# The last layer of a two-layer language-model tower on one Trainium2 core: residual and norm moved into the next pass of maxima, routing split in two, first experts ahead of it

## The chip, the core and the metric

The kernel runs on one core of a Trainium2 chip. A core has a matrix engine (TensorE, PE in the profile; PEld is its weight load), three engines for element-wise work (VectorE or DVE, ScalarE or ACT, GpSimd or POOL), a queue engine (SyncE, SP) that here only issues transfers, on-chip memory in 128 partitions, and eight banks B[0] to B[7] of 128 x 512 float32 in which TensorE leaves its results. The engines run their own instruction lists in order and wait for each other on semaphores: `wait_ge(s[x], n)` holds an engine's list until x has been raised n times. The metric is the device time of one launch in microseconds (us). Before the change three runs gave 902.59, 904.42 and 905.0: median 904.42 us.

## The reference

2048 tokens of width 128. Token embedding, then twice an attention block and a feed-forward block, each with a layer norm ahead and a residual. The change touches only the last of these four blocks and the seam to it:

```python
# L1_attn: 8 heads of width 16, windows of 64 tokens, 512 tokens (a chunk) = 8 windows
scores = local + gate_h * global_bias           # local: q k^T * scale + bias, in each window
thresh = top_k(scores, k_keep)[0][..., -1:]     # k_keep = 44 of 64: the 20 smallest are dropped
attn = softmax(where(scores >= thresh, scores, -1e9))
h = h + (attn @ v) @ w_out + b_out
# L1_ffn, on the layer norm f of h
h_shared = silu(a) * b                          # [a, b] = f @ shared_in_w.T
h_expert = silu(a2) * b2                        # [a2, b2] = f @ expert_in_w.T, one for all experts
group = argmax(f @ group_gate_w.T)              # one of 2 groups, then softmax over its 4 experts,
comb = top-2 of it, normalized                  # and a weight per token and expert
out = h_shared @ shared_out_w.T + b + cnt @ expert_out_bias + sum_e comb[:, e] * (h_expert @ expert_out_weight[e].T)
```

All is float32. Every token goes through all eight expert matrices; the weights comb, mostly zero, are applied to the results.

## The kernel before, in words

Tokens are worked on in 16 tiles of 128, four tiles to a chunk, four chunks c = 0 to 3. There is no planner: each engine's list is written out by hand, and its order is the order of the calls at the end of its block. The first 600 us (embedding, first layer) are not changed.

**Ahead of the loop.** POOL gathers the first layer's results, VectorE adds them and takes the norm of chunk after chunk (L914, helper `normed`). TensorE runs `busy(12)` (24 filler instructions at L1537, `busy(n)` only keeps TensorE working on the identity), then `tokens_over(c)` (sums at L1799, transposes at L1411), `queries_keys(0)` (L1818), `window_scores(0)` (L1856), `queries_keys(1)`; then from the means of all tokens, L1891 and L1900, a bias tile is made on VectorE (L1249 to L1260), which the loop needs.

**The loop**, pass c. VectorE: turns scores into negated scores (L1300, four pieces); their minima (L1308); 32 windows' eight smallest by `max` (L1312), their replacement (L1317), the next eight (L1320), replacement (L1323), the next eight (L1326); this gives the threshold, and L1331 the mask `kept`. Between them stand `window_out(c-1)` (L1275, L1276: divides the attended sums, raises `o_ready`), `residual3` (L1284: adds the projection to the residual H, then `stats` L905, L908) and `normed5` (L914). In pass c it was `residual3(c-2)` and `normed5(c-2)` behind the minima, and `window_out(c-1)` behind the third maxima. POOL: `distance(c)` (L529), `keep(c)` (L544), which raises `p1_ready`; in pass 3 VectorE does keep's product itself (L1338, "the last product"). ScalarE: the exponential `exp_out` (L813), copies of banks (`qk_out` L803, `v_out` L808, L841, L854). TensorE for chunk c: transposes of the weights of attention (L1411), sums over values (L1927, raises `ov_done`), then `queries_keys(c+2)`, `window_values(c+2)` (L1830, L1840), `window_scores(c+2)`; then transposes of window_out's result (`t7_done`), ScalarE's copy of it (L854), and the projection (L1951, L1952, raises `pr_done`). In iteration 2 `channels(0)`, `channels(1)` and the eight gates of chunks 0 and 1 (L1875, L1876, `gates_in`) stood between.

**The tail.** After the loop: residual and norm of chunks 2 and 3, channels(2) and (3) (transposes of the norm, which ScalarE scales, `normed_out`), the routing matmuls for all 16 tiles (L1964), some 30 small VectorE operations on all tiles at once (L1348 to L1375, with helpers at L1144 to L1157 and one exponential on ScalarE, L860), transposes of its result (L1971), which ScalarE copies (L864, `cT`). The gates of chunks 2 and 3 and four calls of `busy` lie beside it. A gate on ScalarE is a Silu (L822) and a copy (L825), and POOL multiplies the two (`gated`, L537). Then chunk by chunk: 12 shared matmuls (L1986, L1987), 4 tiles of experts (L1996: 8 instructions of 128 x 512 a tile), while VectorE weights each tile's eight results (L1394, L1397) and stores the sums (L1402, L1403). SP loads the expert weights `w_ex` into V once `ov_done` is 4 (L382).

## Time and profile before

| | |
|---|---|
| median of 3 runs | 904.42 us (902.59 to 905.0) |
| the profiled execution | 902.81 us, span 901.0 us |
| PE, busy over the span | 776.2 us (86%) |
| DVE | 670.3 us (74%) |
| ACT | 454.7 us (50%) |
| POOL | 211.0 us (23%) |
| mean granted TensorE clock | 0.882 |
| chain that ended last | PE 62%, DVE 25%, ACT 4%, POOL 4%, issue 3%, DMA 2% |

The span runs from the first to the last instruction, in one profiled execution; times in the rows count from its start.
### The profile page before, as it was taken

What the parts mean: (1) busy time and instruction counts of PE and PEld (TensorE: products, weight loads), DVE (VectorE), ACT (ScalarE), POOL (GpSimd) and SP (SyncE); (2) the same over time, 40 slices, a digit from 0 to 9 for tenths busy, and PEclk for the clock granted to TensorE, in tenths of its full rate; (3) what the DMA queues carried; (4) which work ended last, traced back from release to release, by engine and by line L of the source; (5) the groups of instructions that cost most, each with busy time, mean ns of one, the idle gap of its engine ahead of it and who ended that gap; (6) DMA issues with size and microseconds to landing.
All of it is one profiled execution on the core that took longest, in us unless ns stands there. A gap on an engine that the chain in (4) does not pass through costs nothing.

```text
span 901.0 us, 16543 instructions
## 1 busy us (share of the span) xinstructions
PE 776.2 (86%) x6047; PEld 440.6 (49%) x6047; DVE 670.3 (74%) x2157; ACT 454.7 (50%) x890; POOL 211.0 (23%) x241
## 2 busy tenths in 40 slices
PE   5787989999999999999999749948248869999997
PEld 5553435333343333334335649836245644775553
DVE  6895489999999999999931734344999999362665
ACT  1474631888888888888896107712212325132000
POOL 6843120011113113111311240071132244122000
PEclk9998975899999999999999669968656757889999
DMA  3520113321111111111130031110000000100000
GB/s 117 126 37 0 44 38 61 55 68 51 47 48 48 49 47 48 27 29 26 28 80 28 12 103 30 40 44 4 2 1 1 2 1 1 48 1 0 13 12 24
DMA packets 31873, 32.43 MB, mean 36 GB/s; under 512 B 9440, under 2 KB 23536, under 8 KB 31088
## 3 DMA queue, kind: packets, MB, share of 16 engines
q1 hardware_dynamic: 30256, 28.22, 12.7%
q0 software_dynamic: 1536, 3.15, 1.2%
q8 instruction: 48, 0.79, 0.4%
q14 instruction: 33, 0.27, 0.1%
HBM read 16.74 MB, written 5.37 MB: 25 GB/s over the span
## 4 chain that ended last, share of the span: by engine, by line
PE 62%; DVE 25%; ACT 4%; POOL 4%; issue 3%; DMA 2%; SPq 0%; ACTq 0%; DVEq 0%; POOLq 0%
PE banks L1635 14%; PE banks L1622 11%; PE banks L1521 7%; PE banks L1996 6%; DVE s_mq L1014 4%; DVE s_normed L1317 3%; DVE s_normed L1323 3%; PE banks L1537 3%; PE banks L1765 2%; PE banks L1774 2%; PE banks L1411 2%; DVE s_w_rwkv L1312 2%; DVE s_w_rwkv L1320 2%; DVE s_w_rwkv L1326 2%; POOL slots_in L514 2%
## 5 line engine op out<-in xcount | busy, mean ns | idle before, releaser
L1014 DVE TENSOR_REDUCE s_mq<-banks 128x1 f32<-128x512 f32 x512 | 314.2, 681 | 11.5 <-PE banks L1521 9.5
L746 ACT ACTIVATE s_probs<-banks 128x512 f32<-128x512 f32 x344 | 186.9, 596 | 47.7 <-PE banks L1622 29.6
L1521 PE MATMUL banks<-s_kstack,s_qmax 64*128 64x512 f32 x512 | 196.6, 475 | 5.1 <-DVE s_mq L1014 4.4
L1622 PE MATMUL banks<-s_qexp,s_kstack 64*128 64x512 f32 x512 | 186.7, 453 | 0.0
L1622 PEld LDWEIGHTS banks<-s_qexp,s_kstack 64*128 64x128 f32 x512 | 77.4, 187 | 102.0 <-ACT s_probs L746 59.2
L1635 PE MATMUL banks<-s_probs,s_vals 128*32 128x256 f32 x1376 | 110.6, 394 | 1.6 <-ACT s_scratch L722 0.4
L746 ACT ACTIVATE s_scratch<-banks 128x512 f32<-128x512 f32 x168 | 91.3, 596 | 13.7 <-PE banks L1622 4.9
L1537 PE MATMUL banks<-s_ident 128*128 128x128 f32 x422 | 64.9, 321 | 36.8 <-DMA s_vals<-slots_out,s_slot 13.5
L1521 PEld LDWEIGHTS banks<-s_kstack,s_qmax 64*128 64x128 f32 x512 | 80.7, 194 | 21.3 <-DVE s_mq L1014 17.3
L1537 PEld LDWEIGHTS banks<-s_ident 128*128 128x128 f32 x422 | 62.4, 235 | 40.4 <-issue 26.5
L1411 PE MATMUL banks<-s_ident,s_scratch 128*128 128x128 f32 x160 | 30.8, 346 | 47.8 <-POOL s_scratch L544 28.8
L481 POOL TENSOR_TENSOR s_oden<-s_scratch,s_minusone 128x8 f32<-128x8 f32 x15 | 24.7, 1645 | 183.4 <-ACT s_scratch L733 183.4
L1635 PEld LDWEIGHTS banks<-s_probs,s_vals 128*32 128x32 f32 x1376 | 27.6, 108 | 61.1 <-ACT s_probs L746 39.2
L1996 PE MATMUL banks<-s_vals,s_scratch 128*128 128x512 f32 x128 | 56.0, 595 | 0.0
L1635 PE MATMUL banks<-s_scratch,s_vals 128*32 128x256 f32 x672 | 53.7, 391 | 0.7
L1411 PEld LDWEIGHTS banks<-s_ident,s_scratch 128*128 128x128 f32 x160 | 23.2, 177 | 56.7 <-POOL s_scratch L544 29.0
L1996 PEld LDWEIGHTS banks<-s_vals,s_scratch 128*128 128x128 f32 x128 | 24.0, 190 | 29.2 <-issue 28.7
L841 ACT ACTIVATE s_probs<-banks 128x512 f32<-128x512 f32 x16 | 9.3, 597 | 52.2 <-PE banks L1411 52.2
L544 POOL TENSOR_TENSOR s_scratch<-s_scratch 128x2048 f32<-128x2048 f32 x3 | 13.5, 4512 | 75.1 <-DVE s_scratch L1331 75.1
L537 POOL TENSOR_TENSOR s_scratch<-s_scratch,s_probs 128x512 f32<-128x512 f32 x16 | 21.9, 1367 | 38.3 <-ACT s_probs L825 38.3
L519 POOL DMA_INDIRECT s_vals<-slots_out,s_slot x16 | 15.5, 970 | 58.5 <-DMA slots_out<-s_scratch 54.1
L1394 DVE TENSOR_SCALAR s_scratch<-banks,s_cw 128x128 f32<-128x128 f32 x32 | 9.7, 346 | 24.4 <-PE banks L1996 24.4
(294 smaller groups left out, 1228.7 us busy)
## 6 DMA issues: line engine op xcount, KB each, us to landing
s_scratch<-in_moe_w SPq DMA_DIRECT2D x16, 256.0 KB, 3.0
slots_in<-in_zrow SPq DMA_DIRECT2D x16, 92.0 KB
slots_out<-s_scratch SPq DMA_DIRECT2D x11, 128.0 KB, 1.8
s_scratch<-in_pe SPq DMA_DIRECT2D x1, 1024.0 KB, 5.0
s_kstack<-s_fill SPq DMA_DIRECT2D x2, 512.0 KB, 9.4
s_qmax<-s_qhi SPq DMA_DIRECT2D x16, 64.0 KB, 1.9
s_qmax<-s_qlo SPq DMA_DIRECT2D x32, 32.0 KB, 2.0
s_qmax<-s_qhi SPq DMA_DIRECT2D x32, 32.0 KB, 2.0
```

The costliest lines, as they stand in the source:

```text
L481: step(pool.tensor_tensor(den, o[:, :, :, HD], mone[:, :].rearrange("p (t h) -> p t h", h=2), ALU.pow))
L537: pool.tensor_tensor(sl, sl, PB[:, k * CT:(k + 1) * CT], ALU.mult).then_inc(s["hsw_ready"], 1)
L746: act.activation(prob(m)[:, h, :], ring(score_slot(u, k, h)), ACT.Exp, scale=HD ** -0.5).then_inc(s["ring_out"], 1)
L1014: dve.tensor_reduce(mq[:, u % 2, 2 * t + h, kq:kq + 1], mbank(m), AX.X, ALU.max).then_inc(s["mxr_done"], 1)
L1317: did(dve.match_replace(W[:, r, :], t8[:, 0, r, :], ns[:, r, :], NEG))
L1323: did(dve.match_replace(W[:, r, :], t8[:, 1, r, :], W[:, r, :], NEG))
L1411: ins = pe.transpose(dst[:, t * P:(t + 1) * P], src(t), ID[:, :])
L1521: pe.matmul(mbank(m), QM[u % 2][head_rows(h), t * P:(t + 1) * P], KST[head_rows(h), u % PAIRS, kq * CT:(kq + 1) * CT], start=True, stop=Tr ...
L1537: pe.matmul(B[7][:, 0:P], ID[:, :], ID[:, :], start=True, stop=True)
L1622: pe.matmul(ring(r), KST[head_rows(h), u % PAIRS, k * P:(k + 1) * P], QE[u % 2][head_rows(h), :], start=True, stop=True, tile_position=(64 ...
L1635: ins = pe.matmul(B[6][g:g + 32, 0:CT // 2].rearrange("p (a n) -> p a n", n=P), valh(k, 2 * j + h), tiles, start=k == 0, stop=k == TILES - ...
L1996: ins = pe.matmul(B[b0 + half], S[c][:, (2 + k) * CT + t * P:(2 + k) * CT + (t + 1) * P], wex[:, k, half * CT:(half + 1) * CT], start=k == ...
```

## The change

In the loop, VectorE does `window_out(c-1)` behind the first replacement, `residual3(c-1)` behind the second, and `normed5(c-1)` at the end of pass c. TensorE issues `window_scores(c+2)` behind the projection of chunk c, and the gates of chunk 0 in iteration 1, those of chunk 1 in iteration 2, with banks given by `gate_bank`. The gates' second halves go to QHI in place of PB (`probs`). After the loop's last product, the routing runs for the 12 tiles of chunks 0 to 2 (`LATE0`) at once, and for the 4 tiles of chunk 3 (`LATE1`) behind chunk 0's experts. `experts(0, 0)` stands ahead of the last projection, `experts(0, 1)` ahead of the transposed weights; the gates of chunk 3 lie between the tiles of chunk 1. The shared matmuls move from ahead of a chunk's four tiles to between its third and fourth. The expert weights are loaded into QLO, right behind the load of the first layer's slots. `queries_keys(1)` moves behind `window_values(0)`, and all later fillers go but for one of 12 instructions. Semaphore counts are adapted. Not shown: `routed`, which is the routing's list as it was, over the tiles `ts`; `experts`, `shared`, `experts_out`, whose instructions are those of before, with bank 2 for even tiles and 6 for odd.

```diff
+NORM_BANK = (6, 0, 0, 5)
+LATE0, LATE1 = slice(0, 3 * TPC), slice(3 * TPC, TILES)
+def gate_bank(c, k):
+    return ((6, 4), (2, 0), (0, 4), (0, 0))[c][k % 2]
...
+    sp.wait_ge(s["wc_ready"], 1)
+    sp.dma_start(QLO[:, :].bitcast(f32), A["w_ex"]).then_inc(s["wex_in"], 16)
     for j in range(0, XT, 2):
         n = min(2, XT - j)
         sp.wait_ge(s["acc_ready"], j + n)
         sp.dma_start(ysv[:, j:j + n, :], ytile(j, n).rearrange("p (j d) -> p j d", d=D)).then_inc(s["ys_out"], 16)
-    sp.wait_ge(s["ov_done"], CHUNKS)
-    sp.dma_start(V[:, 0:2 * E1 * D], A["w_ex"]).then_inc(s["wex_in"], 16)
...
-    distance(0)
-    keep(0)
-    distance(1)
-    keep(1)
-    distance(2)
-    rstd(5, 0, True)
-    keep(2)
-    distance(3)
-    rstd(5, 1, True)
-    gated(0)
+    for c in range(CHUNKS):
+        distance(c)
+        if c == CHUNKS - 1:
+            gated(0)
+        if c >= 1:
+            rstd(5, c - 1, True)
+        if c < CHUNKS - 1:
+            keep(c)
     gated(1)
-    rstd(5, 2, True)
-    rstd(5, 3, True)
+    rstd(5, CHUNKS - 1, True)
     gated(2)
     gated(3)
     def normed_out(c):
...
+    def route_exp(ready, ts):
+        act.wait_ge(s["gs_ready"], ready)
+        act.activation(gt[1][:, ts, 0:EG], gt[0][:, ts, 0:EG], ACT.Exp).then_inc(s["gs_ready"], 1)
+    def weights_out(banks, c0, done):
+        act.wait_ge(s["cn_done"], done)
+        for k, b in enumerate(banks):
+            ins = act.activation(cT[:, ch(c0 + k)], B[b][0:E1, :], ACT.Copy)
+        ins.then_inc(s["cn_ready"], 1)
     tokens_out(0)
     qk_out(0)
     tokens_out(1)
-    qk_out(1)
     tokens_out(2)
     act.wait_ge(s["xs_done"], 1)
...
     v_out(0)
+    qk_out(1)
     v_out(1)
     exp_out(0)
...
         if c == 2:
-            normed_out(0)
             normed_out(1)
-            gates_out(0)
             gates_out(1)
         act.wait_ge(s["t7_done"], c + 1)
         act.activation(S[5][:, ch(c)], B[4], ACT.Copy).then_inc(s["oT_ready"], 1)
-    normed_out(2)
+        if c == 1:
+            normed_out(0)
+            gates_out(0)
+        if c == 2:
+            normed_out(2)
+            route_exp(3, LATE0)
+    gates_out(2)
+    weights_out((0, 1, 5), 0, 1)
     normed_out(3)
-    act.wait_ge(s["gs_ready"], 3)
-    act.activation(gt[1][:, :, 0:EG], gt[0][:, :, 0:EG], ACT.Exp).then_inc(s["gs_ready"], 1)
-    gates_out(2)
-    act.wait_ge(s["cn_done"], 1)
-    for k in range(4):
-        ins = act.activation(cT[:, ch(k)], B[4 + k][0:E1, :], ACT.Copy)
-    ins.then_inc(s["cn_ready"], 1)
+    route_exp(5, LATE1)
     gates_out(3)
+    weights_out((5,), 3, 2)
...
-        if c >= 2:
-            residual3(c - 2)
         for r in range(32):
             did(dve.max(t8[:, 0, r, :], ns[:, r, :]))
-        if c >= 2:
-            normed5(c - 2)
         settle()
         for r in range(32):
             did(dve.match_replace(W[:, r, :], t8[:, 0, r, :], ns[:, r, :], NEG))
+        if c >= 1:
+            window_out(c - 1)
         for r in range(32):
             settle(31)
...
             did(dve.match_replace(W[:, r, :], t8[:, 1, r, :], W[:, r, :], NEG))
+        if c >= 1:
+            residual3(c - 1)
         for r in range(32):
             settle(31)
             did(dve.max(t8[:, 2, r, :], W[:, r, :]))
         settle()
-        if c >= 1:
-            window_out(c - 1)
         dve.wait_ge(s["e_in"], c + 1)
         kept = dve.tensor_tensor(ns, ns, t8[:, 2, :, DROP - 16:DROP - 15].to_broadcast([P, 32, WS]), ALU.is_le)
...
             dve.tensor_tensor(ex, ex, ns, ALU.mult).then_inc(s["p1_ready"], 1)
-    residual3(CHUNKS - 2)
+        if c >= 1:
+            normed5(c - 1)
+    def routed(ts, bank, turn):
+        n = ts.stop - ts.start
+        dve.wait_ge(s["g2_done"], turn)
+        g2 = B[bank][:, 0:n * (2 + E1)].rearrange("p (t e) -> p t e", e=2 + E1)
...
+        ins.then_inc(s["c2_ready"], 1)
+        dve.wait_ge(s["c2_ready"], turn)
...
+    def shared_out(c):
+        step(dve.tensor_tensor(H[:, tl(c), :], H[:, tl(c), :], rows_over("shb", TPC), ALU.add))
+        dve.wait_ge(s["sh_done"], c + 1)
+        dve.tensor_tensor(H[:, tl(c), :], H[:, tl(c), :], bt4(4), ALU.add).then_inc(s["xev_ready"], 1)
+        dve.wait_ge(s["xev_ready"], UNITS + c + 1)
+    routed(LATE0, 1, 1)
     window_out(CHUNKS - 1)
     residual3(CHUNKS - 1)
-    normed5(2)
-    normed5(3)
...
     for c in range(CHUNKS):
-        dve.wait_ge(s["sh_done"], c + 1)
-        step(dve.tensor_tensor(H[:, tl(c), :], H[:, tl(c), :], rows_over("shb", TPC), ALU.add))
...
+        experts_out(c, 0)
+        experts_out(c, 1)
+        if c == 0:
+            normed5(CHUNKS - 1)
+        experts_out(c, 2)
+        shared_out(c)
+        experts_out(c, 3)
         step(dve.tensor_tensor(OA, OA, OBB, ALU.add))
         dve.tensor_tensor(H[:, tl(c), :], H[:, tl(c), :], OA, ALU.add).then_inc(s["fin_ready"], 1)
+        dve.wait_ge(s["fin_ready"], c + 1)
+        if c == 0:
+            routed(LATE1, 5, 2)
...
+    def gate_in(c, k):
+        pe.wait_ge(s["fT_ready"], c + 1)
+        m, half = divmod(k, 2)
+        if c == CHUNKS - 1:
+            pe.wait_ge(s["gb_copied"], 4 * c + k)
+        elif 4 * c + k >= 2:
+            pe.wait_ge(s["gb_copied"], 4 * c + k - 1)
+        x = S[5][:, ch(c)]
+        b0 = gate_bank(c, k)
+        pe.matmul(B[b0], win[:, m, half * P:(half + 1) * P], x, start=True, stop=True)
+        pe.matmul(B[b0 + 1], win[:, m, H1 + half * P:H1 + (half + 1) * P], x, start=True,
+                  stop=True).then_inc(s["in_done"], 1)
+    def routes_in(c0, c1, bank):
...
-    busy(12)
+    busy(6)
     tokens_over(0)
     queries_keys(0)
+    tokens_over(1)
     window_scores(0)
-    tokens_over(1)
-    queries_keys(1)
     tokens_over(2)
     tokens_over(3)
     pe.wait_ge(s["xm_ready"], 1)
-    pe.wait_ge(s["qk_ready"], 8)
+    pe.wait_ge(s["qk_ready"], 4)
     for k in range(4):
         ins = pe.matmul(B[4][:, k * WS:(k + 1) * WS], wl[:, k * P:(k + 1) * P], xm[:, :], start=True, stop=True)
...
     window_values(0)
+    queries_keys(1)
     window_values(1)
     window_scores(1)
     for c in range(CHUNKS):
         if c == CHUNKS - 1:
-            busy(12)
+            channels(2)
+            for _ in range(6):
+                pe.matmul(B[2][:, 0:P], ID[:, :], ID[:, :], start=True, stop=True)
+            pe.wait_ge(s["fT_ready"], 3)
+            routes_in(0, 3, 1)
+        if c == 2:
+            pe.wait_ge(s["gb_copied"], 4)
         pe.wait_ge(s["p1_ready"], c + 1)
         for k in range(4):
...
             window_values(c + 2)
-            window_scores(c + 2)
         if c == 2:
             pe.wait_ge(s["ns_ready"], 4 * CHUNKS)
-            channels(0)
             channels(1)
-            gates_in(0)
-            gates_in(1)
+            for k in range(4):
+                gate_in(1, k)
         if c == CHUNKS - 1:
-            for _ in range(5):
-                pe.matmul(B[4][:, 0:P], ID[:, :], ID[:, :], start=True, stop=True)
+            pe.wait_ge(s["wex_in"], 16)
+            experts(0, 0)
         pe.wait_ge(s["o_ready"], c + 1)
         if c + 2 < CHUNKS:
...
         ins.then_inc(s["pr_done"], 1)
-    pe.wait_ge(s["gb_copied"], 8)
-    busy(12)
-    channels(2)
+        if c + 2 < CHUNKS:
+            window_scores(c + 2)
+        if c == 1:
+            channels(0)
+            gate_in(0, 0)
+            pe.wait_ge(s["h3_ready"], 2)
+            for k in range(1, 4):
+                gate_in(0, k)
+    pe.wait_ge(s["gs_ready"], 3)
+    gate_in(2, 0)
+    pe.wait_ge(s["h3_ready"], CHUNKS)
+    for k in range(1, 4):
+        gate_in(2, k)
+    experts(0, 1)
+    pe.wait_ge(s["c2_ready"], 1)
+    pe.wait_ge(s["gb_copied"], 12)
+    weights_over(0, 0)
+    weights_over(1, 1)
+    weights_over(2, 5).then_inc(s["cn_done"], 1)
+    experts(0, 2)
+    pe.wait_ge(s["cn_ready"], 1)
+    shared(0)
     channels(3)
-    busy(4)
+    experts(0, 3)
     pe.wait_ge(s["fT_ready"], CHUNKS)
-    pe.wait_ge(s["h3_ready"], CHUNKS)
-    for t in range(TILES):
...
+    routes_in(3, 4, 5)
+    gate_in(3, 0)
+    experts(1, 0)
+    gate_in(3, 1)
+    experts(1, 1)
+    gate_in(3, 2)
+    experts(1, 2)
+    shared(1)
+    gate_in(3, 3)
+    experts(1, 3)
+    pe.wait_ge(s["c2_ready"], 2)
+    weights_over(3, 5).then_inc(s["cn_done"], 1)
+    for c in range(2, CHUNKS):
+        experts(c, 0)
+        experts(c, 1)
+        experts(c, 2)
+        if c == CHUNKS - 1:
+            pe.wait_ge(s["cn_ready"], 2)
+        shared(c)
+        experts(c, 3)
```

## Rows read from the trace of the kernel before

**Rows 1.** The page: granted TensorE clock in tenths, 40 equal slices.
```profile
PEclk9998975899999999999999669968656757889999
```

**Rows 2.** Chain of waits, last layer's loop: start us, us, engine, output, line.
```profile
628.34 2.50 DVE s_scratch L1300 x4
...
660.11 2.49 DVE s_scratch L1300 x4
...
675.30 4.05 DVE s_w_rwkv L1320 x32
...
685.56 4.07 DVE s_w_rwkv L1326 x32
```

**Rows 3.** Timeline, TensorE then ScalarE, pass c=1: start, us, work [idle before].
```profile
669.29 6.64 PE L1927 MATMUL banks<-s_vals,s_probs 64*64 64x32 f32 x128 [0.69 <-ACT s_probs L841]
675.86 6.34 PE L1818 MATMUL banks<-s_scratch,s_w_l 128*128 128x512 f32 x8
...
692.85 0.80 PE L1951 MATMUL banks<-s_w_l,s_scratch 128*128 128x128 f32 x2 [0.69 <-ACT s_scratch L854]
...
698.64 3.52 PE L1411 MATMUL banks<-s_ident,s_scratch 128*128 128x128 f32 x16
...
684.76 1.90 ACT L813 ACTIVATE s_scratch<-s_scratch 128x2048 f32<-128x2048 f32 x1
```

**Rows 4.** Timeline, VectorE, pass c=3: residual, maxima, last product.
```profile
735.47 0.69 DVE L1284 TENSOR_TENSOR s_resid<-s_resid,banks 128x512 f32<-128x512 f32 x1 [0.84 <-PE banks L1952]
...
737.39 4.12 DVE L1312 MAX8 s_w_rwkv<-s_scratch 128x8 f32<-128x64 f32 x32
...
766.87 3.24 DVE L1338 TENSOR_TENSOR s_scratch<-s_scratch 128x2048 f32<-128x2048 f32 x1
```

**Rows 5.** Timeline, TensorE then VectorE, ahead of the loop.
```profile
597.11 5.49 PE L1537 MATMUL banks<-s_ident 128*128 128x128 f32 x24 [13.50 <-DMA s_vals<-slots_out,s_slot]
...
623.85 1.08 PE L1891 MATMUL banks<-s_xm,s_w_l 128*128 128x64 f32 x8
...
614.35 1.11 DVE L914 TENSOR_SCALAR s_normed<-s_resid,s_mv,s_ra 128x128 f32<-128x128 f32 x4 [0.47 <-POOL s_ra L425]
```

**Rows 6.** Timeline, TensorE, from the gates in the loop to the routing's end.
```profile
747.04 2.08 PE L1875 MATMUL banks<-s_scratch,s_w_in 128*128 128x512 f32 x2 [0.87 <-ACT s_scratch L817]
...
756.91 1.02 PE L1875 MATMUL banks<-s_scratch,s_w_in 128*128 128x512 f32 x2
...
765.84 0.49 PE L1951 MATMUL banks<-s_w_l,s_scratch 128*128 128x128 f32 x2 [0.69 <-ACT s_scratch L854]
...
769.16 4.57 PE L1537 MATMUL banks<-s_ident 128*128 128x128 f32 x24
...
776.69 3.80 PE L1927 MATMUL banks<-s_vals,s_probs 64*64 64x32 f32 x128 [0.69 <-ACT s_probs L841]
...
788.33 5.49 PE L1537 MATMUL banks<-s_ident 128*128 128x128 f32 x24
...
795.88 3.74 PE L1964 MATMUL banks<-s_w_g,s_scratch 128*128 128x10 f32 x32 [0.21 <-ACT s_scratch L817]
...
812.52 1.91 PE L1971 MATMUL banks<-s_ident,s_gt 128*8 128x128 f32 x16 [1.65 <-DVE s_cw L1375]
```

**Rows 7.** Timeline, VectorE then ScalarE, the routing.
```profile
799.65 0.19 DVE L1348 TENSOR_TENSOR s_gt<-banks,s_rows 128x32 f32<-128x32 f32 x1 [6.68 <-PE banks L1964]
...
802.29 1.28 ACT L822 ACT_TABLE_LOAD   x1
```

**Rows 8.** Chain of waits: first and second of four chunks of experts.
```profile
826.76 13.93 PE banks L1996 x32
844.72 13.93 PE banks L1996 x32
```

**Rows 9.** A window: PE, PEld, DVE, ACT, POOL busy, PEclk, DMA.
```profile
786.00:788.00 2.00, 2.00 (x10) 1.43 (x8) 0.00 (x0) 0.00 (x0) 0.00 (x0) 0.76 0.00 0
```

**Rows 10.** DMA issues: the expert weights, KB, us to landing.
```profile
s_vals<-in_w_ex SPq DMA_DIRECT2D x1, 1024.0 KB, 5.1
```

232 lines of the change are left out of this document (106 added, 126 removed).

## The prediction

> **What bounds the kernel now.** I read the page's clock line first, then the chain of waits, then the timeline of each engine from 597 us on, since the diff touches nothing of weight ahead of that. The clock line has its low digits in slices 27 to 36 [rows 1]: there TensorE works in bursts, at 1.2 GHz much of the time. From 628.34 us the chain runs through VectorE (the loop of four passes of maxima) [rows 2]; the loop's last product for chunk 3 ends it near 770.0 us (766.87 + 3.2) [rows 4]. From there the chain is TensorE's, with VectorE's routing between: projection, routing, gates, and then 16 tiles of experts, each chunk 17.96 us (844.72 - 826.76) [rows 8]. Of these, 13.93 are the four tiles of experts (3.48 each) and 4.0 the shared matmuls. The change lives in three stretches: ahead of the loop (to 628.34), the loop (628.34 to 770.0, 141.7 us), the tail (770.0 to the last expert matmul, at 826.76 + 3 x 17.96 + 13.93 = 894.6; 124.6 us). I sum each against the profiled execution: 902.8 us, span 901.0. The median of the runs is 904.4, so 1.6 above it.
>
> **Ahead of the loop: about 4.2 us less.** Twelve filler transposes' worth go (busy(12) to busy(6): 24 instructions take 5.49 us, so 2.7) [rows 5], of which chunk 0 gains only some 1.8 us, as its norm is late next. The queries and keys of chunk 1 leave the path: 8 matmuls behind tokens_over(1). What is late next is the norm of chunks 2 and 3: the last one ends at 614.35 + 1.11 = 615.46 [rows 5]. Chunk 2's norm is ready near 613.9; at half clock tokens_over(2) takes 2.7 us, the sums of tokens_over(3) 1.6 and its transposes 1.1, so the matmuls of L1891 start at 619.3 instead of 623.85 [rows 5]. They come 4.5 us before the loop (628.34 - 623.85) [rows 2, 5]. Allowing 0.3 for half clock in them, the loop starts at 624.1: -4.2 (bounds -5.6 with the clock up early, -2.6 with it down all through). The moved queries and keys then lie under pass 0 (31.8 us, 660.11 - 628.34) [rows 2], where TensorE is idle for over 20 us.
>
> **The loop: about 13.7 us more.** VectorE's work per pass only moves; what decides is whether its inputs are there. Call a pass's start (first L1300) zero.
> In pass 1, VectorE ends the first replacement at 15.2 (675.30 - 660.11) [rows 2]. window_out(0) now stands there, and needs the sums L1927: 669.29 + 6.64 = 675.93, so 15.8 [rows 3]. Wait 0.7 with the semaphore. It takes 1.3 us, the next maxima and replacement 10.3 (685.56 - 675.30) [rows 2]; VectorE is at residual3(0) at 27.4. That waits for the projection pr_done(0). TensorE has, after the sums, queries_keys(2) and window_values(2), until 684.2 (24.1); then the transposes wait for v_out(2), and their copy on ScalarE is queued behind exp_out(1), 684.76 + 1.90 = 686.66 [rows 3], so the copy ends at 27.2. The projection's 16 matmuls take 5.8 us at half clock (692.85 to 698.64) [rows 3] and 3.3 at full (765.84 to 769.16) [rows 6]. It ends between 30.6 and 33.1; I take 4.4 us for it, 31.7. VectorE waits 3.2 to 5.7, say 4.3 us, where before it waited 0.84 one pass later [rows 4], twice: -1.7 in all. Behind the waiting VectorE stand the third maxima, kept, and the norm, and behind those POOL's keep and all of TensorE's next chunk; nothing overtakes.
> Pass 2 is the same with the sums 1.1 us earlier (kept is done before the norm): TensorE's sums end at 14.7, no wait at window_out(1); projection ends at 30.5, VectorE arrives at 26.7: wait 3.8 (2.7 to 5.3).
> Pass 3: scores of chunk 3, channels(0) and the four gates of chunk 0 now stand ahead of the transposes. Four gates took 9.9 us when they began at half clock (747.04 to 756.91) [rows 6], 6.9 at full. Starting 4 us before the pass they end near 5.4 to 6.5, so the sums near 15.1: a wait of at most 0.6 at window_out(2). After them come channels(1) and the gates of chunk 1 (6.9 to 9.9), then copy and projection: 28.8 to 32, VectorE arrives at 26.7. Wait 2 to 5.5; I take 4.3.
> Residual and stats of chunk 2 enter before the last product: 1.95 us (735.47 to 737.39) [rows 4]. Sum: 0.7 + 4.3 + 3.8 + 4.3 - 1.7 + 1.95 = 13.4, with 0.3 for window_out(2) 13.7. Bounds: 8.9 with the shortest waits, 18 with the longest.
>
> **The tail: about 5.3 us less.** By stretches of before (profile) and after.
> (a) From the last product to the sums L1927: before 6.7 us (770.0 to 776.69) [rows 6]. Now: normed5(2) 1.1, channels(2) 0.7 to 1.1, filler 1.4 to 2.7, the 24 routing matmuls of 12 tiles. 32 took 3.6 (795.88 to 799.47), so 2.7 full, 4.8 half [rows 6]. Then VectorE's first steps, the exponential (from 799.65 to 802.27) [rows 7], for ScalarE's copies of chunk 3's transposed attention weights are now queued behind route_exp; and 2.5 us of those copies and transposes. Sum 11.2 to 15; I take 13.1: +6.4.
> (b) L1927 then starts after a thin stretch: 3.8 before [rows 6], 6.64 at half clock [rows 3]; half-way 5.2: +1.4.
> (c) The filler behind it (2.3) becomes experts(0,0), useful work: 3.5 full and 7.0 half, so 5.2.
> (d) The first routing (12.9 us, 799.65 to 812.52) [rows 6, 7] now ends at about the same time as the sums, under them. The filler, channels and routing matmuls of 788.33 to 799.47 (11.1 us) [rows 6] shrink to 1.7 for chunk 3, and the 4.7 us of filler and wait ahead of 812.52 go, as experts(0,1) needs no weights.
> (e) Second routing: VectorE starts it when chunk 0 is done; ScalarE's gates_out(3) stands behind route_exp(5), and gate_in(3,1) waits for it. VectorE needs 3.7 us to finish chunk 0 behind the last tile's matmuls, 2.2 to the exponential, ScalarE 0.3 for it, 1.28 for the table load [rows 7] and 1.1 for two activations; TensorE has 1.0 of routing, 1.7 of gate_in(3,0) and 3.5 of experts(1,0) to put against it: 8.6 - 6.1 = a stall of 2.5 us. Then experts(1,2) waits some 1.1 for VectorE, which has been 9 us in the routing. Bounds 0 and 6.
> Adding up after: 13.1 + 5.2 + 5.2 + 1.4 (transposes, copy) + 3.4 (projection) + 8.6 (gates of 2) + 15 x 3.48 (experts) + 16.1 (shared) + 6.9 (gates of 3) + 3.6 (weights, channels, routing of 3) + 3.6 (stalls) = 119.3 against 124.6: -5.3. Bounds: 108.9 with every clock full and no stall (-15.7), 125 with (a) at its end, the sums at 6.6, a half-clock first tile and 6 us of stalls.
> What follows the last matmul is as before.
>
> **The weights' transfer** moves from the tail to behind the slots' loads on SP. It takes 5.1 us for 1 MB [rows 10]; the next thing behind it on the queue is a write at 546.2 us, and it can go at 535. Cost 0, at most 5.1 if it delays the slots. POOL's gates move ahead of its rstd; on time by 2 us or more, 0.
>
> **Two rules of the Trainium skill, weighed.** In the trace the Silu table load begins at 802.29, 0.02 us after the exponential, and takes 1.28 us, with the next activation right behind [rows 7]. The Trainium skill, "ScalarE: Activation LUTs", section "What ACT_TABLE_LOAD costs", puts a switch at about 2.66 us, as a drain is added; by it the stall in (e) would be 1.4 us longer. The row decides here.
> In a window where TensorE was busy all 2.00 us its granted clock was 0.76, on the way down to half [rows 9]: it was in the projection, and fell without idling. The Trainium skill, "TensorE: Matmul & The Clock Gate", Part 1, says the default is throttled and "activity releases the throttle"; by it a tail with no idle stretch would stay at 2.4 GHz, which is the first rival below.
>
> **Sum.** -4.2 + 13.7 - 5.3 = +4.2 us: 902.8 + 4.2 = 907.0 on the profiled execution. The runs' median lies 1.6 above that execution and its lowest run 0.2 below it; I put the new median at 907.5.
>
> **Rivals.**
> 1. The clock stays up. Projection 3.3 us in every pass, gates 6.9, expert tiles at once at full. Loop +8.9, ahead -4.2, tail -11.6 (108.9 plus 1.9 for half of (a)'s spread and 2.2 of stalls): -6.9, 895.9 profiled, about 896.5. For it: far fewer idle stretches in the tail. Against it: projection and small 64-row sums pulled the clock down before [rows 3, 9], and they stay. This is the other side: with the shortest waits it is faster by 0.3% from a tail saving of 7.4 us on (8.9 - 4.2 - 7.4 = -2.7).
> 2. Half clock all through: loop +18, ahead -2.6, tail -2.6: +12.8, 915.6. For it: the loop's TensorE bursts are each preceded by 9 us or more of idling. Against: the 128 x 512 matmuls brought it up each time.
> 3. The early experts pay for the waits. Loop +11, ahead -4.2, tail -7: 0, between -2.7 and +2.7 about 904. For it: each wait of the loop holds VectorE, while the tail is TensorE's, so their errors are not tied. Against it: it needs the waits short and the tail's stalls as well.
> 4. The weights' transfer delays the slots: forecast plus up to 5.1, 912.
>
> **Chances.** Forecast 0.45, rival 1 0.25, rival 2 0.1, rival 3 0.17, rival 4 0.03. No change is within 0.3% (2.7 us), about what a measurement of this kernel tells from none: 901.7 to 907.1. The forecast's own spread (903 to 912) straddles its upper edge: a quarter of it counts as same, with rival 3's half. Faster 0.29, same 0.21, slower 0.50. Range 895 to 914: rival 1 in, the end of rival 2 out.
>
> **What would show it.** Right: VectorE idle 3 to 5 us ahead of L1284 in passes 1, 2 and 3, released by the projection; the loop 150 us or longer; sums of chunk 3 starting 12 us or more after the last product; experts(0,0) ahead of the projection. Wrong: no idle ahead of the residual (copies not queued behind the exponential), a tail under 112 us, or a clock at full in the projections. Experts for chunk 2 and 3 should still take 17.9 us each.

## The result: 911.27 us against 903.84, slower by 0.84%

The changed kernel took 911.27 us (median of 6 runs, 909.2 to 912.15). The kernel before, run beside it, took 903.84 (6 runs, 900.97 to 905.0). The ratio is 1.0084 [1.0068 to 1.01]. The forecast was 907.5, that is 0.34% above the median that it started from. So the sign was right and the time lies in the range, but the slowdown is more than twice the one forecast. The profiled execution took 911.59 us with a span of 909.6, which is 8.6 more than the 901.0 before.

First the page of the changed kernel (the rows of busy tenths, then TensorE's clock, in 40 slices).

```profile
PE   4787989999999999999999479578086886599897
DVE  6896489999999999999901824257998999524655
PEclk9999975999999999999998679878575677579999
```

A slice is 22.7 us (909.6 / 40). Against [rows 1] the low digits of the clock lie in slices 27 to 36 again, but slice 35 (773 to 796 us), where the tail begins, reads 5 and had 8 before. TensorE is busy only half of it, while VectorE is at 9 or 8 from slice 29 to 34. Next the timelines (start us, duration us, engine, line, operation, operands; in brackets the idle time before and who ended it). VectorE from the residual of pass 1 to the end of the loop:

```profile
622.76 2.48 DVE L1320 SCALAR_TENSOR_TENSOR s_scratch<-banks,s_dec 128x512 f32<-128x512 f32 x4
...
684.61 0.69 DVE L1304 TENSOR_TENSOR s_resid<-s_resid,banks 128x512 f32<-128x512 f32 x1 [3.39 <-PE banks L2026]
...
692.90 5.29 DVE L930 TENSOR_SCALAR s_scratch<-s_resid,s_mv,s_rab 128x128 f32<-128x128 f32 x4
698.11 2.47 DVE L1320 SCALAR_TENSOR_TENSOR s_scratch<-banks,s_dec 128x512 f32<-128x512 f32 x4
...
725.23 0.69 DVE L1304 TENSOR_TENSOR s_resid<-s_resid,banks 128x512 f32<-128x512 f32 x1 [0.42 <-PE banks L2026]
...
767.08 0.69 DVE L1304 TENSOR_TENSOR s_resid<-s_resid,banks 128x512 f32<-128x512 f32 x1 [1.66 <-PE banks L2026]
...
773.16 3.12 DVE L1349 TENSOR_TENSOR s_scratch<-s_scratch,s_w_rwkv 128x2048 f32<-128x2048 f32 x1
776.32 3.23 DVE L1356 TENSOR_TENSOR s_scratch<-s_scratch 128x2048 f32<-128x2048 f32 x1
779.47 1.10 DVE L930 TENSOR_SCALAR s_scratch<-s_resid,s_mv,s_rab 128x128 f32<-128x128 f32 x4
```

L1320 is the first operation of a pass (L1300 before), L1304 the residual, L1349 the mask `kept`, L1356 the last product, L930 the norm. The waits for the projection are there, 3.39, 0.42 and 1.66 us, shorter than forecast. What the forecast does not have is the norm of 5.29 us at 692.90. GpSimd at that moment:

```profile
693.06 4.53 POOL L552 TENSOR_TENSOR s_scratch<-s_scratch 128x2048 f32<-128x2048 f32 x1 [5.06 <-DVE s_scratch L1349]
```

TensorE in the tail, from the transposes of the norm of chunk 2 on (L1446, `channels(2)`; the expectations below call them state sums, and the sums over values at L2003 window sums):

```profile
780.63 1.11 PE L1446 MATMUL banks<-s_ident,s_scratch 128*128 128x128 f32 x4 [13.59 <-DVE s_scratch L930]
781.54 2.77 PE L1980 MATMUL banks<-s_ident 128*128 128x128 f32 x12
784.10 5.13 PE L1914 MATMUL banks<-s_w_g,s_scratch 128*128 128x10 f32 x24
...
794.93 6.64 PE L2003 MATMUL banks<-s_vals,s_probs 64*64 64x32 f32 x128 [0.69 <-ACT s_probs L857]
801.51 5.76 PE L1945 MATMUL banks<-s_qlo,s_scratch 128*128 128x512 f32 x8
...
845.24 1.10 PE L1906 MATMUL banks<-s_scratch,s_w_in 128*128 128x512 f32 x2 [2.42 <-ACT s_qhi L831]
```

The last expert matmul ends at 903.19. By the forecast's stretches:

| stretch | before | after | forecast | measured |
|---|---|---|---|---|
| start of the loop | 628.34 | 622.76 | -4.2 | -5.6, of which -2.5 is not the change's (below) |
| loop, first L1320 to the end of the last product | 141.7 | 156.8 | +13.7 | +15.1 |
| tail, to the last expert matmul | 124.5 | 123.6 | -5.3 | -0.9 |

In the first row, the fillers ahead of the loop, whose start the gathers set, began at 594.64 us in this execution and at 597.11 before [rows 5]:

```profile
594.64 2.93 PE L1572 MATMUL banks<-s_ident 128*128 128x128 f32 x12 [13.43 <-DMA s_vals<-slots_out,s_slot]
```

In the runs below, whose code is the same up to there, they begin anywhere from 594.95 to 598.06, so these 2.5 us are not the change's, and 3.1 are left for it. (The expectation of `f_front` below works with 1.5 and 4.1 instead; no row shows them.) The sum is -2.5 - 3.1 + 15.1 - 0.9 = +8.6. Each kernel has one profiled execution, and the stretches are those of that one.

### The profile page after: what moved, and what is told of

Its sections match the earlier page's. It is cut to its first block, busy times and chain, and to the rows that moved or that the text cites. A ratio compares the mean times of both kernels' runs of the same rounds, so it can differ in the third digit from the quotient of the medians.

```text
span 909.6 us, 16417 instructions
## 1 busy us (share of the span) xinstructions
PE 773.7 (85%) x5947; PEld 436.4 (48%) x5947; DVE 681.9 (75%) x2194; ACT 459.7 (51%) x895; POOL 210.7 (23%) x241
## 4 chain that ended last, share of the span: by engine, by line
PE 67%; DVE 17%; POOL 6%; ACT 5%; issue 3%; DMA 2%; SPq 0%; DVEq 0%; ACTq 0%; POOLq 0%
PE banks L1670 14%; PE banks L1657 11%; PE banks L1556 7%; PE banks L1945 6%; DVE s_mq L1030 3%; PE banks L1446 3%; PE banks L2003 2%; PE banks L1800 2%; PE banks L1809 2%; PE banks L1906 2%; PE banks L1907 2%; POOL slots_in L521 2%; POOL s_vals L526 2%; DVE s_st L921 1%; PE banks L1852 1%
## 5 line engine op out<-in xcount | busy, mean ns | idle before, releaser
L1446 PE MATMUL banks<-s_ident,s_scratch 128*128 128x128 f32 x160 | 29.9, 334 | 56.6 <-POOL s_scratch L552 32.3
L1572 PE MATMUL banks<-s_ident 128*128 128x128 f32 x320 | 47.0, 311 | 36.2 <-DMA s_vals<-slots_out,s_slot 13.4
L1572 PEld LDWEIGHTS banks<-s_ident 128*128 128x128 f32 x320 | 45.2, 226 | 38.5 <-issue 24.8
L1945 PE MATMUL banks<-s_qlo,s_scratch 128*128 128x512 f32 x128 | 60.4, 623 | 0.0
L1670 PEld LDWEIGHTS banks<-s_probs,s_vals 128*32 128x32 f32 x1376 | 27.5, 108 | 61.1 <-ACT s_probs L751 39.0
L1446 PEld LDWEIGHTS banks<-s_ident,s_scratch 128*128 128x128 f32 x160 | 22.4, 171 | 66.5 <-POOL s_scratch L552 32.6
L1945 PEld LDWEIGHTS banks<-s_qlo,s_scratch 128*128 128x128 f32 x128 | 25.2, 201 | 30.5 <-issue 29.9
L545 POOL TENSOR_TENSOR s_scratch<-s_scratch,s_qhi 128x512 f32<-128x512 f32 x16 | 22.0, 1393 | 40.5 <-ACT s_qhi L831 40.5
L1670 PEld LDWEIGHTS banks<-s_scratch,s_vals 128*32 128x32 f32 x672 | 13.4, 107 | 29.6 <-ACT s_probs L751 13.3
```

The costliest lines, as they stand in the source:

```text
L545: pool.tensor_tensor(sl, sl, GV[:, k * CT:(k + 1) * CT], ALU.mult).then_inc(s["hsw_ready"], 1)
L1446: ins = pe.transpose(dst[:, t * P:(t + 1) * P], src(t), ID[:, :])
L1572: pe.matmul(B[7][:, 0:P], ID[:, :], ID[:, :], start=True, stop=True)
L1670: ins = pe.matmul(B[6][g:g + 32, 0:CT // 2].rearrange("p (a n) -> p a n", n=P), valh(k, 2 * j + h), tiles, start=k == 0, stop=k == TILES - ...
L1945: ins = pe.matmul(B[b0 + half], S[c][:, (2 + k) * CT + t * P:(2 + k) * CT + (t + 1) * P], wex[:, k, half * CT:(half + 1) * CT], start=k == ...
```

## Experiments: the part ahead of the loop

The kernel before, with this part alone (`f_front`):

```
-            busy(12)
+            busy(6)
             tokens_over(0)
             queries_keys(0)
-            window_scores(0)
             tokens_over(1)
-            queries_keys(1)
+            window_scores(0)
...
             window_values(0)
+            queries_keys(1)
             window_values(1)
```

> The kernel before with only the part ahead of the loop changed: six fillers fewer and the second chunk's queries and keys behind the first window sum. Theory 1: the loop starts 4.1 us earlier, as it did in the changed kernel once the 1.5 us are taken off by which its gathers had ended earlier, the loop itself stays at 141.7 and the tail at 124.5: 905.5 - 4.1 = 901.4, ratio 0.9955. Rival: the stretch ahead of the loop is set by the gathers and the clock, and what the first pass gets earlier it waits for at the second chunk's window scores: no change, 905.5.

Measured: 898.46 us against 902.84, ratio 0.9949 [0.9932 to 0.9967]. The gain is right in cause and, by the runs' medians, in size (4.4 us for 4.1). Its profiled execution shows it less evenly. The loop starts at 621.79, 6.6 us earlier, of which 0.6 are the gathers' (the fillers begin at 596.48), and takes 141.55, as before; the tail, with the same code as before, takes 127.0 where it took 124.4. So 5.9 us were gained ahead of the loop and 2.6 lost in the tail.

From the start of the fillers to the start of the loop it takes 31.2 us before, 28.1 in the changed kernel and 25.3 here, although the two last have the same code in it. What differs is the clock. The windows of that stretch (busy us of PE, PEld, DVE, ACT and POOL, then the granted clock), first of the changed kernel, then of `f_front`:

```profile
611.40:622.00 10.60, 10.35 (x60) 9.99 (x60) 2.96 (x12) 1.42 (x3) 0.39 (x1) 0.53 0.00 0
```

```profile
611.40:622.00 10.60, 9.24 (x189) 8.79 (x187) 5.35 (x25) 1.93 (x4) 1.26 (x2) 1.00 0.01 2
```

The runs below fall into the same two groups: 28.1 to 28.5 us in `a_norm`, `k_both` and `e_gates`, 25.1 to 25.5 in the others. No other part of the change was tried by itself on the kernel before.

## Experiments: the loop

Four edits of the changed kernel, each undoing or moving one thing. First the norm of chunks 0 and 1 goes back behind the first maxima of the next pass, where it stood before the change (`a_norm`):

```
                 did(dve.max(t8[:, 0, r, :], ns[:, r, :]))
+            if c >= 2:
+                normed5(c - 2)
...
-            if c >= 1:
+            if c == CHUNKS - 1:
                 normed5(c - 1)
```

> The changed kernel with normed5 of chunks 0 and 1 taken from the end of passes 1 and 2 and put behind the first maxima of the next pass (its place before the change). Theory 1 (the two costs stand in for one another): at a pass's end the norm (5.29 us for 4 tiles, twice, instead of 1.1) is held up by GpSimd's keep, but TensorE's chain starts at kept all the same, so time taken off VectorE there comes back as a longer wait at the residual: norms 1.1 us, the waits ahead of the residual grow from 0.4 to about 4.6 us in pass 2 and from 1.7 to about 5.9 in pass 3, and the kernel's time stays within 1 us of the changed one. Rival (the norm's stretch is paid in full): 8.4 us less.

Measured: 911.59 us, ratio 1.0069 [1.0045 to 1.0093].

```profile
702.48 1.10 DVE L930 TENSOR_SCALAR s_scratch<-s_resid,s_mv,s_rab 128x128 f32<-128x128 f32 x4
...
743.13 4.71 DVE L930 TENSOR_SCALAR s_scratch<-s_resid,s_mv,s_rab 128x128 f32<-128x128 f32 x4
```

One norm is back at 1.10. The other ran into GpSimd's gated products of chunk 0, which stood there (742.82 to 747.77), and took 4.71. The waits ahead of the residual are now 3.49, 4.79 and 3.92. The loop took 158.5. Nothing is won: where the norm got cheap, the wait grew.

Next the residual and its statistics go behind the third maxima (`b_resid`):

```
-            if c >= 1:
-                residual3(c - 1)
             for r in range(32):
                 settle(31)
                 did(dve.max(t8[:, 2, r, :], W[:, r, :]))
+            if c >= 1:
+                residual3(c - 1)
```

> The changed kernel with residual3 moved from behind the second replacement to behind the third maxima, 4.1 us later on VectorE. Theory 1: the three waits ahead of the residual (3.39, 0.42, 1.66 us, 5.5 in sum) vanish, everything else stays: 5.0 to 5.5 us less than the changed kernel. Rival (TensorE's chain from kept to the next chunk bounds the loop, the wait only shows it): under 1.5 us less, with new waits at window_out or at the scores.

Measured: 909.74 us, ratio 1.0056 [1.0037 to 1.0075]; loop 153.0, that is 3.8 less. The waits for the projection are 0.78, 0 and 0. In their place the norm waits for its reciprocal root, and it still takes 5.28:

```profile
692.00 5.28 DVE L930 TENSOR_SCALAR s_scratch<-s_resid,s_mv,s_rab 128x128 f32<-128x128 f32 x4 [1.19 <-POOL s_rab L430]
```

Both edits together (`ab_both`):

> Both edits of the two runs before. Theory 1: now the 8.4 us of the norm's stretch are free as well, less what VectorE then waits for the projection behind the third maxima (0.3 us in pass 2, 1.5 in pass 3): 12 us less than the changed kernel, more than the two single edits added (5.5 and 0). Rival (norm paid in full): the two single edits add up, 13.9 less with 8.4 of them already in the first. Rival 2 (TensorE bounds the loop): under 3 us less.

Measured: 906.47 us, ratio 1.0016 [1.0 to 1.0032]; loop 149.7. That is half of what was expected. The norm of chunk 1, beside the gated products, takes 3.23 us, that of chunk 2 takes 4.94, and the tail grows from 123.6 to 127.3.

Then a test of the norm's cause itself (`i_keep`): GpSimd's product waits until the norm is done.

```
             pool.wait_ge(s["kept"], c + 1)
+            if c >= 1:
+                pool.wait_ge(s["xh6_ready"], c)
             pool.wait_ge(s["e_ready"], c + 1)
```

> The changed kernel with one wait more: GpSimd's product of the kept probabilities starts only when VectorE's norm of the chunk before has ended. Theory 1: the norms at the end of passes 1 and 2 took 5.29 and 5.30 us because GpSimd's product of 4.5 us ran beside them, both with operands in SBUF alone; behind the wait they take 1.1 each, VectorE's next operation (from PSUM) doesn't suffer in turn, as it didn't in the kernel before where the same product ran beside it, and the loop is 8.4 shorter less about 1 us for waits that show up instead: 148 to 149 and a time of about 904 (902 to 906). Rival: the norm is slow by its own access (four tiles of 128x128 with per-row scalars at this place), then it stays at 5.3, GpSimd's product is 5.3 later, the minimum's user starts later and the time is 911 or more.

Measured: 910.29 us, ratio 1.008 [1.0056 to 1.0104]. VectorE's timeline and GpSimd's:

```profile
684.30 0.69 DVE L1306 TENSOR_TENSOR s_resid<-s_resid,banks 128x512 f32<-128x512 f32 x1 [4.82 <-PE banks L2028]
...
692.59 1.11 DVE L932 TENSOR_SCALAR s_scratch<-s_resid,s_mv,s_rab 128x128 f32<-128x128 f32 x4
...
725.86 0.69 DVE L1306 TENSOR_TENSOR s_resid<-s_resid,banks 128x512 f32<-128x512 f32 x1 [4.72 <-PE banks L2028]
...
693.83 4.51 POOL L554 TENSOR_TENSOR s_scratch<-s_scratch 128x2048 f32<-128x2048 f32 x1 [6.15 <-issue]
```

The statistics of the norm's line (shortest, median and longest instruction in ns, first and last start) say it in one row each, first of the changed kernel, then of this one:

```profile
L930 DVE TENSOR_SCALAR s_scratch<-s_resid,s_mv,s_rab x32: 333/341/4533, 17.1 to 827.1; 128x128 f32<-128x128 f32 x32
```

```profile
L932 DVE TENSOR_SCALAR s_scratch<-s_resid,s_mv,s_rab x32: 333/342/831, 17.2 to 824.3; 128x128 f32<-128x128 f32 x32
```

The median is 341 and 342 ns; the longest is 4533 in the one, the length of GpSimd's product (4.53), and 831 in the other. So the norm was not slow in itself; one of its four instructions stood still while GpSimd worked. On the mechanism theory 1 is shown. On the time it fell: expected was 904, measured 910.29, and the loop took 159.4, 2.6 more. The waits ahead of the residuals of passes 2 and 3 went from 0.42 to 4.72 us and from 1.66 to 4.92, and one of 0.74 came ahead of the window normalisation (`window_out`) of pass 2. Pass 1 has 2.1 us more of waits too, but no edited instruction comes before them; more on that below.

The reason is in the distance from GpSimd's product to the residual that waits. In the changed kernel the product ends at 693.06 + 4.53 = 697.59 and the residual of pass 2 starts at 725.23, 27.6 us later. With the edit it ends at 698.34 and the residual starts at 725.86, 27.5 us later. TensorE and ScalarE need these 27.5 us for transposes, copies, sums, the next chunk's work and the projection, whatever VectorE does. VectorE itself needs 725.23 - 0.42 - 698.19 = 26.6 us from the end of the norm to the residual. With a norm of 5.29 beside the product it arrives just in time. With a short norm it arrives early and waits. So the norm's stretch stands in for the wait: who shortens the norm alone gains nothing, and who moves the residual alone gains only a part (`b_resid`).

Removing both (`k_both`, the edits of `b_resid` and `i_keep`) is the test of that:

> The changed kernel with both: the residual behind the third maxima, and GpSimd's product behind VectorE's norm. Theory 1: the norm's slow overlap and the wait for the projection are two separate costs that stood in for one another in each run that took away one of them; with both away the loop falls from 156.8 to about 149 (norms 1.1 each behind a wait of 1.2 for the reciprocal root, waits ahead of the residual 1 to 2 each) and the time to 905 (903 to 907). Rival: TensorE's and ScalarE's chain from one pass to the next sets the pace whatever VectorE does: the loop stays at 153 or more and the time at 909 or more.

Measured: 907.03 us, ratio 1.0045 [1.0023 to 1.0067]; the loop took 147.45, 9.3 less than 156.8.

```profile
687.03 0.67 DVE L1306 TENSOR_TENSOR s_resid<-s_resid,banks 128x512 f32<-128x512 f32 x1
...
692.39 1.12 DVE L932 TENSOR_SCALAR s_scratch<-s_resid,s_mv,s_rab 128x128 f32<-128x128 f32 x4 [1.19 <-POOL s_rab L430]
...
772.94 4.94 DVE L932 TENSOR_SCALAR s_scratch<-s_resid,s_mv,s_rab 128x128 f32<-128x128 f32 x4 [0.90 <-POOL s_rab L430]
```

The loop does what theory 1 said. Of its 9.3 us the time shows only about 4. The passage from the loop to the tail takes 3.7 back (tail 127.3 for 123.6): the third norm, of chunk 2, now meets GpSimd's gated products of chunk 1 (772.88 to 777.79) and takes 4.94 us instead of 1.10. TensorE's tail hangs on that norm. The same products no longer stand beside `kept` and the last product, which take 2.26 and 2.29 us instead of 3.12 and 3.23; 1.8 of the loop's 9.3 is that. Another 1.8 is lost ahead of the loop, where the gathers were 1.9 later in this execution.

## Experiments: the tail

The gates of chunk 1 behind the projection (`e_gates`), to give TensorE work in the 13.59 us:

```
                 if c == 2:
                     pe.wait_ge(s["ns_ready"], 4 * CHUNKS)
                     channels(1)
                     for k in range(4):
                         gate_in(1, k)
```

These lines move from ahead of the transposes of the window values to behind the projection of chunk 2; ScalarE's gates follow.

> The changed kernel with the state sums and gates of chunk 1 behind the projection of chunk 2 rather than ahead of it. Theory 1: the projection is 3 us or more earlier in pass 3, so the 1.66 us wait ahead of the residual goes, and TensorE works for 9 of the 13.6 us in which it idled ahead of the state sums of chunk 2, which keeps its clock up in the first part of the tail (window sums 5.2 instead of 6.6): 4 faster, 907 (905 to 909). Rival: GpSimd's gated products of chunk 1 then start later and collide with VectorE's last products and with the reciprocal root of chunk 2: they take back 2 to 4, 909 to 912.

Measured: 912.21 us, ratio 1.0096 [1.0076 to 1.0116]. The rival held. At 912.21 it is even a little above the rival's range. The wait of 1.66 us is gone, but GpSimd's last gated products run until 783.4 and the norm beside them takes 3.01 us:

```profile
777.87 3.23 DVE L1355 TENSOR_TENSOR s_scratch<-s_scratch 128x2048 f32<-128x2048 f32 x1
781.02 3.01 DVE L929 TENSOR_SCALAR s_scratch<-s_resid,s_mv,s_rab 128x128 f32<-128x128 f32 x4
```

Two runs on TensorE's clock. `c_warm` puts 96 filler instructions (busy(48)) ahead of the transposes of the norm of chunk 2:

> The changed kernel with 96 filler instructions (identity matmuls) on TensorE in the 13.6 us in which it idles ahead of channels(2), with nothing of the real work moved. Theory 1 (the tail is late because TensorE works at 1.2 GHz there): routing matmuls 5.1 to 2.8 us, transposes of chunk 3 1 us less, sums 6.64 to 3.8, first expert tile 5.8 to 3.5: 7 us less than the changed kernel (5 to 8). Rival (the chain VectorE routing, exponential, copies sets the tail, the clock hides behind it): 2 us less at most.

Measured: 909.83 us, ratio 1.0058 [1.0038 to 1.0079]. That is 1.4 us less than the changed kernel, 2.3 by the ratios, where 5 to 8 were expected. From the end of the norm at 782.24 to the last window normalisation at 799.33 it takes 17.1 us at a mean clock of 0.70, against 21.1 at 0.50 in the changed kernel (780.57 to 801.69). So this stretch is 4.0 us shorter with the same work in it. But the gain ends at the sums over values:

```profile
784.13 2.75 PE L1914 MATMUL banks<-s_w_g,s_scratch 128*128 128x10 f32 x24
...
792.57 6.64 PE L2004 MATMUL banks<-s_vals,s_probs 64*64 64x32 f32 x128 [0.69 <-ACT s_probs L857]
799.14 5.48 PE L1945 MATMUL banks<-s_qlo,s_scratch 128*128 128x512 f32 x8
```

The routing matmuls take 2.75 us instead of 5.13, but the sums still take 6.64 and the first expert tile 5.48, as the clock is back at 0.50 from 790 to 800 us. And the loop of this execution is 3.7 us longer (160.5), with the same code, as in the next run.

`d_early` puts useful work there, the first expert tile (the fillers go to another bank):

```
                 if c == CHUNKS - 1:
+                    pe.wait_ge(s["gb_copied"], 8)
+                    pe.wait_ge(s["wex_in"], 16)
+                    experts(0, 0)
                     channels(2)
```

> The changed kernel with the first expert tile and the six fillers ahead of the state sums of chunk 2 rather than behind the last window sum. Theory 1: in the last pass TensorE idles 13.6 us ahead of those sums, so that the tile's 5.8 us leave the path after the last product and warm the clock for what follows; VectorE then waits for the window sum's successor 1.4 us less hidden: 5.8 - 1.4 = 4.4 faster, about 907. Rival: the tail is set by ScalarE's and VectorE's chain of gates, routing and expert sums, and the tile ahead of time is only waited for elsewhere: within 1 us of 911.3.

Measured: 910.65 us, ratio 1.0083 [1.0058 to 1.0108], that is, no gain. The tail of its profiled execution is 3.7 us shorter (119.97 against 123.64), as theory 1 had it, but the loop is 3.7 longer (160.45 against 156.79), although the code there is the same: in pass 1 a wait of 0.67 ahead of the window normalisation is new and the one ahead of the residual is 4.82 instead of 3.39, and in pass 3 it is 3.09 instead of 1.66. The windows from 662 to 672 us, in which both kernels do the sums over values and then queries and keys, first of the changed kernel, then of this one:

```profile
662.00:672.00 10.00, 9.31 (x138) 6.91 (x138) 9.90 (x88) 1.80 (x4) 1.02 (x1) 0.67 0.01 2
```

```profile
662.00:672.00 10.00, 9.31 (x132) 7.68 (x132) 9.23 (x83) 1.14 (x2) 0.09 (x1) 0.50 0.01 2
```

The sums take 4.79 us in the one and 6.64 in the other. The clock was granted differently in the same work. Both c_warm and i_keep show the long form of pass 1 too (4.83 and 4.82). Why one kernel gets the 0.67 there and another the 0.50 stays open. It moves 1.4 to 2.1 us at a time here and 3 us ahead of the loop (28.1 or 25.3 us, above), and single terms of one execution are not to be trusted below that.

## Experiments: another order of the same change

`h_all` keeps what the change wants and avoids each collision seen so far. Its core on VectorE:

```
-                if c >= 1:
+                if 1 <= c < CHUNKS - 1:
                     window_out(c - 1)
+                if c >= 2:
+                    normed5(c - 2)
...
+                if c == CHUNKS - 1:
+                    window_out(c - 1)
...
-                if c >= 1:
+                if c == CHUNKS - 1:
                     residual3(c - 1)
                 for r in range(32):
                     did(dve.max(t8[:, 2, r, :], W[:, r, :]))
+                if 1 <= c < CHUNKS - 1:
+                    residual3(c - 1)
```

> The whole change in another order: the norm of the chunk before the last one goes behind the first replacement of the next pass (where GpSimd has nothing with two SBUF operands), the residual behind the third maxima in passes 1 and 2 and behind the second replacement in pass 3, the last window normalisation ahead of the first routing, the first expert tile and eight fillers ahead of the state sums of chunk 2, the gates of chunk 1 three quarters behind the projection, GpSimd's last gated products ahead of the last reciprocal root, the second expert tile between the gates. Theory 1: costs add up; loop 143 to 144 in place of 156.8 (-13), tail 110 in place of 123.6 (-14): 884 (880 to 890). Rival: the pieces hide behind one another as in the two moves together (which gave 6 of 12 expected), half of it comes: 897 or more.

Measured: 896.31 us (12 runs), ratio 0.9936 [0.9915 to 0.9956]: faster than both kernels, but 12 us short of theory 1, at the rival's edge. The loop took 147.4 and the tail 117.9. A wait of 3.81 us ahead of the residual of pass 3 stayed, and TensorE ran at half clock from 780 to 800.

`j_all` mends that order: in pass 3 the residual moves behind the last product, and the sums over values of chunk 3 move ahead of the transposes of chunk 2's norm.

```
+                if c == CHUNKS - 1:
+                    residual3(c - 1)
                     normed5(c - 1)
...
                 ins.then_inc(s["ov_done"], 1)
+                if c == CHUNKS - 1:
+                    pe.wait_ge(s["gb_copied"], 8)
+                    channels(2)
                 pe.wait_ge(s["o_ready"], c + 1)
```

> The reordered kernel (h_all) with four more moves: the residual of chunk 2 behind the last product instead of ahead of the third maxima, the window sums of chunk 3 ahead of the state sums of chunk 2 and of the routing matmuls, these in the 1.4 us in which VectorE normalises the window, and the first expert tile behind the last projection, its eight fillers left out. Theory 1: from the last product on TensorE has 108 us of work and waits 10 us in h_all; the 3.81 us wait ahead of the residual goes, the sums of chunk 3 start about 1.2 us after the last product instead of 11.2, TensorE's waits shrink to 4 to 5 and its stretch at half clock by a third: span 893.9 - 3.8 - 5.5 - 2 = 882.6, time 885 (880 to 890). Rival: the clock stays at half through the window sums and the projection, or the routing comes late and gates and expert tiles wait for it: 892 or more.

Measured: 892.72 us, ratio 0.9889 [0.9869 to 0.9909]. The loop fell to 140.6, below the 141.7 of before, with the same operations inside it: the residual of chunk 2 stands behind the last product again. The tail, which holds that residual, grew to 120.7, and here the rival held. Timeline and windows of TensorE:

```profile
769.54 6.26 PE L2008 MATMUL banks<-s_vals,s_probs 64*64 64x32 f32 x128 [0.69 <-ACT s_probs L857]
...
778.16 5.13 PE L1925 MATMUL banks<-s_w_g,s_scratch 128*128 128x10 f32 x24
...
788.91 6.19 PE L1956 MATMUL banks<-s_qlo,s_scratch 128*128 128x512 f32 x8
```

```profile
770.00:780.00 10.00, 9.60 (x138) 9.13 (x134) 2.30 (x8) 2.36 (x3) 0.00 (x0) 0.50 0.01 3
780.00:790.00 10.00, 10.00 (x34) 7.69 (x34) 5.50 (x29) 1.83 (x3) 0.00 (x0) 0.50 0.00 0
```

TensorE was busy 19.6 of 20 us and was granted 0.50, the lower of its two levels (1.2 GHz), all through. From 765 to 770 us the clock had been at 1.00; it fell as the sums began, without an idle stretch ahead of them longer than the usual copies (0.69).

`l_best` moves three tiles within the tail (expert tiles (0,2) and (0,3) each one step ahead, the shared product of chunk 1 ahead of expert tile (1,2)).

> The reordered kernel j_all with three tiles moved within TensorE's tail: expert tile (0,2) ahead of the transposes of the routing weights, tile (0,3) between them and the shared product of chunk 0, and the shared product of chunk 1 ahead of tile (1,2). Theory 1: TensorE's stalls of 1.27 us (waiting for the last gates of chunk 2) and 1.81 us (waiting for VectorE's expert sums behind the second routing) in j_all are covered, the work stays the same: 892.7 - 3.1 = 889.6 (888 to 891.5). Rival: VectorE's expert sums are then late in their turn, or the granted clock falls for as long elsewhere: within 1 us of 892.7.

Measured: 887.24 us against 905.08, ratio 0.9813 [0.9786 to 0.984]. This is 1.9% faster than the kernel before and the best of the study, and below the expected range. Of the step from `j_all`, the 1.27 and 1.81 us stalls are gone. Most of it isn't the edit's: up to the residual of chunk 3 the two kernels have the same code, and that residual starts at 786.72 instead of 791.51. Of these 4.8 us the sums over values give 2.1, as they took 4.13 us where they had taken 6.26. The span is 6.5 us shorter in all, so behind that residual only 1.7 is left for the edit, where 3.1 was expected.

```profile
766.89 4.13 PE L2008 MATMUL banks<-s_vals,s_probs 64*64 64x32 f32 x128 [0.69 <-ACT s_probs L857]
```

## Why the prediction was wrong, and where it was right

Two steps failed. The size of the miss lies in the tail: its terms (a), (b) and (c), priced half-way between the clock's two levels, add up to 23.5 us and measured 27.6. The mechanism that was wrong lies in the loop: the moved norm was carried at 1.1 us and took 5.3, which the shorter waits hid.

**Ahead of the loop (-4.2): right** by the runs of that part alone, 4.4 us (902.84 - 898.46). The traces show 3.1 in the changed kernel and 5.9 in `f_front`, near the two bounds of the forecast (-2.6 with the clock down, -5.6 with it up), and the clock was 0.53 in the one and 1.00 in the other.

**The loop (+13.7, measured +15.1): the size nearly right, the make-up wrong.** The waits ahead of the residual, forecast at 4.3, 3.8 and 4.3 us, came out at 3.39, 0.42 and 1.66, 5.5 in all against 12.4. The step that failed here is the price of the moved norm. It stands in the sentence "VectorE's work per pass only moves", where each normed5 was carried at 1.1 us from rows at another place. At its new place it starts within 0.2 us of GpSimd's product and takes 5.3: twice 4.2 more. The mask `kept` of pass 3 stands beside the gated products and takes 3.12 against the 2.29 of the other passes; before it took 2.48 there, so 0.6 is new. Adding up: waits 5.5, norms 8.4, kept 0.6, old waits gone -1.7, residual and statistics 1.9, together 14.7 of the 15.1. The forecast of the waits themselves was not far off for the norm that it assumed: with the norm at 1.1, `i_keep` shows 4.82, 4.72 and 4.92 (GpSimd's product is 0.8 later in it). The loop's sum came out nearly right because the cost left out hid most of the cost put in, which is luck in the sum, not insight.

Trace rows and a page of the Trainium skill agree on this one (SBUF is the on-chip memory). One norm instruction lasted 4.533 us beside a GpSimd product of 4.53. "SBUF — State Buffer", section "SBUF: two separate sides", says that VectorE, in certain modes or with two operands there, and GpSimd take one pair of ports as an exclusive lock for a whole instruction, and that "the other fully blocks". The rule was there to be weighed when the norm was moved next to GpSimd's product, and was not. In which mode the norm runs no run shows.

The trace of the kernel before had the price as well. One of the small routing operations, with two operands in SBUF and 0.22 us long, takes 1.20 when it starts beside a gated product:

```profile
803.36 0.22 DVE L1145 TENSOR_TENSOR s_gt<-s_gt,s_gs 128x64 f32<-128x64 f32 x1
...
804.90 1.20 DVE L1145 TENSOR_TENSOR s_gt<-s_gt,s_gs 128x64 f32<-128x64 f32 x1
...
804.74 2.58 POOL L537 TENSOR_TENSOR s_scratch<-s_scratch,s_probs 128x512 f32<-128x512 f32 x2 [12.92 <-ACT s_probs L825]
```

**The tail (-5.3, measured -0.9): here is the miss of 4.4 us.** From the last product to the end of the gates of chunk 2 (820.38) the forecast has 13.1 + 5.2 + 5.2 + 1.4 + 3.4 + 8.6 = 36.9 us; measured are 40.8. From there on it has 82.4; measured are 82.8. So nearly all of the miss is in terms (a), (b) and (c), which were taken half-way between the clock's two levels:

- (a) from the last product to the sums: 15.4 for 13.1, above even its upper bound of 15. Norm 1.1, its transposes 0.9, fillers 2.6 (given 1.4 to 2.7), routing matmuls 5.0 (given 2.7 to 4.8), then 5.8 for exponential, copies and transposes.
- (b) the sums: 6.64 for 5.2.
- (c) the first expert tile: 5.6 from start to start for 5.2.

What stands behind (a) is a stretch that the forecast did not work out. With the gates of chunk 1 done ahead of the projection, TensorE has nothing to do from 767.0 to 780.6, and behind that it stays at half clock. The windows from 772 us on, first before, then after:

```profile
772.00:782.00 10.00, 9.06 (x161) 8.46 (x160) 1.30 (x5) 2.17 (x4) 1.20 (x2) 0.84 0.12 15
782.00:792.00 10.00, 9.31 (x42) 7.75 (x41) 3.08 (x14) 0.60 (x1) 1.20 (x2) 0.67 0.22 92
792.00:802.00 10.00, 9.79 (x62) 8.21 (x62) 3.02 (x14) 2.73 (x3) 0.00 (x0) 0.84 0.00 0
```

```profile
772.00:782.00 10.00, 1.37 (x7) 1.37 (x8) 8.51 (x15) 0.21 (x1) 5.40 (x3) 0.50 0.00 0
782.00:792.00 10.00, 9.03 (x43) 8.62 (x42) 2.12 (x11) 2.35 (x4) 0.00 (x0) 0.50 0.01 2
792.00:802.00 10.00, 9.04 (x137) 8.57 (x138) 5.01 (x28) 1.91 (x4) 0.00 (x0) 0.50 0.01 2
```

The clock before was 0.84, 0.67 and 0.84; now it is 0.50 three times. `c_warm` prices it: with fillers in the idle stretch, the way from the norm to the window normalisation is 4.0 us shorter. That the clock costs this much there is shown, by one trace. It does not account for (b) and (c): the sums took 6.64 us in `c_warm` too, at a clock that had been 0.96 from 780 to 790 us. That idling alone brings the clock down is not shown either, as `j_all` had 0.50 with TensorE busy. What took it down in the sums stays open; before, the same sums took 3.80 [rows 6]. By "activity releases the throttle" (the Trainium skill, "TensorE: Matmul & The Clock Gate", Part 1) the clock would have come up in `j_all`; the measurement decides. The prediction had given rival 1 only 0.25 because projection and small sums had pulled the clock down before, and for the sums that held.

**Step (e) held:** a stall of 2.42 us ahead of gate_in(3,1), forecast 2.5. The one ahead of experts(1,2), forecast 1.1, did not come. **The weights' transfer** cost nothing that the trace shows. **POOL's gates**, priced at 0 as they were on time, were on time but not free: beside them VectorE's own products and norms stand still, which cost 0.6 us more than before here and up to 3.8 in the experiments (4.94 for a norm of 1.10). Of **the rivals** none described what happened: the clock neither stayed up nor fell all through; it stayed at half in the 30 us where the change had put its gain. The tail's -0.9 is short even of rival 2's -2.6.

## What to carry to other kernels

Before an operation is moved, list what the other engines run at its new place, not only whether its inputs are there; a duration from one neighbourhood is no price for another, above all between VectorE and GpSimd with operands in SBUF. Where two costs lie in parallel on one path, test the removal of each and of both: here the loop went from 156.8 us to 159.4 with the one removed, to 153.0 with the other and to 147.5 with both. And when work is pulled away from an engine with two clock levels, work out the idle stretch that it leaves and price what follows at the lower level.

## What the runs showed of the hardware

- One 128x128 norm tile on VectorE (341 ns by itself) lasts 4.53 us when it starts beside a GpSimd product with both operands in SBUF. It works the other way round too: GpSimd's first small step of the reciprocal root, 0.19 us by itself, took 2.14 while VectorE formed the kept mask.

```profile
689.11 2.14 POOL L421 TENSOR_SCALAR s_ve<-s_mv 128x4 f32<-128x4 f32 x1 [24.26 <-DVE s_mv L926]
```

- VectorE's operations from the banks were not held up: the first operation of a pass takes 2.47 us at 698.11 in the changed kernel, with GpSimd idle, and 2.48 at 693.61 in `i_keep`, with GpSimd's product beside it.
- 24 routing matmuls with 10 columns took 5.13 us at the granted 0.50 and 2.75 in `c_warm`, where the clock was 0.96 from 780 to 790 us. The sums of 128 small matmuls took 6.64 at 0.50 and 4.13 in `l_best`, where the clock was at 1.00 from 765 to 770 us and at 0.50 from 770 on. So small products follow the clock as well, and the clock fell from its upper to its lower level while TensorE was in these sums.
- The granted clock can differ between kernels in a stretch where their code is the same (0.67 or 0.50 from 662 to 672 us, 0.53 or 1.00 from 611 to 622 us) and moves a wait by 1.4 us and the start of the loop by 3. What decides it was not found.
